# Order of GpSimd's indirect DMAs in the edge stage of a graph layer: pairs of gathers and pairs of scatters in place of single ones

**Profiler page.** The page is one execution under the profiler, slowest core; times in us unless marked ns, Lnnn a source line. Parts: engine busy times, 40 slices in busy tenths (PEclk is TensorE's granted clock), DMA queues, the critical chain, the costliest instruction groups (busy, mean ns, idle before and its releaser), DMA issues.

```text
span 2745.1 us, 44269 instructions
## 1 busy us (share of the span) xinstructions
PE 2273.4 (83%) x11396; PEld 1778.6 (65%) x11396; DVE 1763.3 (64%) x4489; ACT 1637.6 (60%) x2694; POOL 2042.1 (74%) x1600
## 2 busy tenths in 40 slices
PE   5888878888888888888888888888888888888737
PEld 4666666666766766666666666666666676676624
DVE  5566766666666666666666666666666666666556
ACT  5766656656656666565565565565565565565436
POOL 0278888888888888888888888888888888888720
PEclk9988888888888888888888888888888888888868
DMA  7877666666666666666666666666666666666563
GB/s 250 240 145 133 133 135 133 136 133 130 127 124 121 124 124 123 121 126 123 121 124 124 124 121 125 123 122 122 125 123 122 124 124 123 122 126 115 96 178 144
DMA packets 258492, 364.44 MB, mean 133 GB/s; under 512 B 66208, under 2 KB 173664, under 8 KB 258464
## 3 DMA queue, kind: packets, MB, share of 16 engines
q0 software_dynamic: 153360, 218.34, 47.0%
q1 hardware_dynamic: 103168, 138.77, 17.5%
q10 hardware_dynamic: 1936, 7.01, 0.6%
HBM read 234.32 MB, written 129.64 MB: 133 GB/s over the span
## 4 chain that ended last, share of the span: by engine, by line
issue 38%; POOL 30%; PE 13%; DMA 10%; ACT 4%; DVE 3%; POOLq 1%; SPq 1%; ACTq 0%; DVEq 0%
POOL agg L531 17%; POOL work L511 13%; DMA agg<-work,target 7%; PE z3a L826 3%; PE z L778 2%; PE z3b L826 2%; PE z2a L791 1%; ACT L594 1%; PE z2b L791 1%; DMA x_sb<-x 1%; ACT work L661 1%; ACT work L594 1%; DMA work<-env_d 1%; POOLq L316 1%; PE cps L814 1%
## 5 line engine op out<-in xcount | busy, mean ns | idle before, releaser
L531 POOL DMA_INDIRECT agg<-work,target x784 | 1244.8, 1588 | 247.1 <-issue 229.9
L511 POOL DMA_INDIRECT work<-hn_tab,dst_c x784 | 783.3, 999 | 314.1 <-issue 233.1
L791 PE MATMUL z2a<-a_p,w_p 64*128 64x512 f32 x588 | 244.9, 534 | 349.7 <-DVE a_p L1032 346.1
L826 PE MATMUL z3a<-a_p,f_p 128*128 128x512 f32 x1176 | 485.5, 562 | 0.0
L826 PEld LDWEIGHTS z3a<-a_p,f_p 128*128 128x128 f32 x1176 | 290.5, 254 | 189.5 <-issue 133.1
L1019 DVE TENSOR_TENSOR target<-is_dup,src_c 128x8 int32<-128x8 f32 x98 | 16.4, 168 | 594.8 <-DMA agg<-work,target 594.7
L791 PEld LDWEIGHTS z2a<-a_p,w_p 64*128 64x128 f32 x588 | 121.8, 238 | 397.3 <-DVE a_p L1032 365.9
L843 PE MATMUL wa<-f_p,a_p 128*128 128x256 f32 x2352 | 353.3, 296 | 0.0
L843 PE MATMUL wb<-f_p,a_p 128*128 128x256 f32 x2352 | 351.7, 295 | 0.0
L644 ACT ACTIVATE a_p<-z2a,b_sb 128x512 fp32r<-128x512 f32 x196 | 135.0, 689 | 362.9 <-PE z2a L791 362.4
L826 PE MATMUL z3b<-a_p,f_p 128*128 128x512 f32 x1176 | 314.9, 404 | 0.0
(11 more groups left out here) (168 smaller groups left out, 4036.0 us busy)
## 6 DMA issues: line engine op xcount, KB each, us to landing
src_r_all<-src_rows SPq DMA_DIRECT2D x196, 256.0 KB, 4.1
work<-dist SPq DMA_DIRECT2D x196, 128.0 KB
work<-env_d SPq DMA_DIRECT2D x196, 128.0 KB
work<-agg SPq DMA_DIRECT2D x20, 640.0 KB, 5.2
work<-hn_tab,dst_c POOLq DMA_INDIRECT x784, 3.7
agg<-work,target POOLq DMA_INDIRECT x784
x_sb<-x SPq DMA_DIRECT2D x10, 640.0 KB, 6.1
agg<-own SPq DMA_DIRECT2D x10, 640.0 KB, 4.6
```

Source lines behind the costliest of these rows:

```text
L511: pool.indirect_dma_start(out=hn_g[q][j // 2][:, (j % 2) * HID:(j % 2 + 1) * HID], out_offset=None, in_=hn_tab, in_offset=bass.IndirectOff ...
L531: pool.indirect_dma_start(out=agg[i], out_offset=bass.IndirectOffsetOnAxis(ap=target[q][:, j:j + 1], axis=0), in_=summed[q][j // 2][:, (j ...
L791: i = nc.tensor.matmul(z2[m][:], w23_p[wi][part, m * P:(m + 1) * P], a1_p[q][ai][part, :], start=term == 0, stop=term == 2)
L826: i = nc.tensor.matmul(z3[m][:], f2_p[wi][:, kk, m * P:(m + 1) * P], a2_p[c1][ai][:, kk, :], start=kk + term == 0, stop=kk + term == 3)
```

**Starting point.**

| | before |
|---|---|
| time, median of 3 runs | 2747.0 us (2744.26 to 2747.53) |
| the profiled execution: time, span | 2746.97 us, 2745.1 us |
| GpSimd (POOL) busy | 2042.1 us, 74% of the span |
| TensorE (PE) busy | 2273.4 us, 83%, mean granted clock 0.845 |
| VectorE (DVE) busy | 1763.3 us, 64% |
| ScalarE (ACT) busy | 1637.6 us, 60% |
| gathers, L511 | 784, mean 999 ns |
| scatters, L531 | 784, mean 1588 ns |
| queue of the indirect DMAs (q0) | 218.34 MB, 47.0% of 16 DMA engines |

**Task.**

```python
h = relu(layernorm(x))
rbf = exp(-0.5 * ((d[:, None] - centers) / (abs(widths) + EPS_W)) ** 2)
r = rbf * env[:, None]
r = silu(r @ rbf_w1 + rbf_b1) @ rbf_w2 + rbf_b2
W = silu(r @ filt_w1 + filt_b1)
W = silu(W @ filt_w2 + filt_b2) @ filt_w3 + filt_b3      # a filter for each edge
msg = (h[dst] @ node_w + node_b) * W
agg = segment_sum(msg, src, num_segments=6250)
hh = h + agg
out = layernorm(hh) * ln_g + ln_b
result = x + out * sigmoid(out @ gate_w + gate_b)
```

**Change tried.** In each superchunk GpSimd's order is gather 0, gather 1, scatter 0, scatter 1, gather 2, gather 3, scatter 2, scatter 3, and so on, in place of gather 0, scatter 0, gather 1, scatter 1. The instructions, their waits and their buffers stay as they are.

```diff
             def superchunk(s, n, q):
                 if exists(s, N_SUPER):
                     pool.wait_ge(dst_in[q], 16 * (n + 1))
-                for j in range(8):
-                    if exists(s, N_SUPER):
-                        if j % 2 == 0:
-                            wait_past(pool, msg_ready, s * 4 - 8 + j // 2 + 1)
-                            if not isinstance(s, int):
-                                pool.sem_inc(pool_pass, 1)
-                        gather(s, n, q, j)
-                    if exists(s - 2, N_SUPER):
-                        scatter(s - 2, n - 1, q, j)
+                for first in range(0, 8, 2):
+                    for j in range(first, first + 2):
+                        if exists(s, N_SUPER):
+                            if j % 2 == 0:
+                                wait_past(pool, msg_ready, s * 4 - 8 + j // 2 + 1)
+                                if not isinstance(s, int):
+                                    pool.sem_inc(pool_pass, 1)
+                            gather(s, n, q, j)
+                    for j in range(first, first + 2):
+                        if exists(s - 2, N_SUPER):
+                            scatter(s - 2, n - 1, q, j)
```

**Effect.** Slower: a run takes 1.4% more time than it did.

The changed kernel takes 2785.05 us (2783.05 to 2785.75) against 2746.58 us beside it: slower by 38.5 us, ratio 1.014, 95% interval 1.0123 to 1.0158. The forecast was 2727 us and a faster kernel.

What follows compares the result with a forecast made beforehand. The prediction took GpSimd to set the pace in the edge stage, 2493 us of the span. Fewer switches would save 23 us, of which it took 20: from 2747 to 2727 us, range 2712 to 2752.

Steps and rivals of the forecast that it cites:

- GpSimd bounds the edge stage: Edge stage: GpSimd sets the pace, 3.18 us per gather and scatter, 784 of each, 2493 us of the span.
- An instruction costs more after one of the other kind: GpSimd's edge stage: gathers take 1.00 us alternating against 0.95 in a row, scatters 1.58 against 1.54 to 1.55.
- The change halves the switches, so it saves 0.06 us a group: Each group of four: second gather saves 0.04 us, second scatter 0.02; 384 x 0.06 = 23 us gained.
- The landings leave 1.7 us to spare, so they do not bind: Scatters into one table need 4.6 us between them and stay near 6.3 us apart, so about 1.7 us is spare.
- The forecast's own way to a slower kernel: Two gathers delay a scatter's landing past the spare time: 98 x 0.6 = 59 us, about 2800 us; slower had chance 0.12.

**Why the prediction was wrong.**

The main cause: GpSimd sets the pace of the edge stage, and in pairs it is busy longer with the same instructions. Its two kinds of indirect DMA were busy 34.3 us longer in a span that grew by 37.4 us. With four tables of sums in place of two, where no scatter waited for a landing beyond the usual gap of 0.30 us, pairs still cost 33.3 us (2772.72 against 2739.42). The order gather, scatter, scatter, gather, which has the same neighbours at other places, took 2779.52 us.

- **GpSimd bounds the edge stage.** This step held. Two gathers and two scatters grew from 6.36 to 6.44 us with their gaps; 384 such groups x 0.08 = 31 us. With four tables and groups of four gathers and four scatters, GpSimd was busy 13.2 us less with the two kinds than when it alternated, and the time fell by 13.0 us. The time followed GpSimd's durations in both directions.
- **An instruction costs more after one of the other kind.** Right, and GpSimd's gathers and scatters with the whole layer left out show it: 0.95 and 1.55 us in long runs, 1.02 and 1.57 to 1.58 us alternating. The Trainium skill, "DMA: Bandwidth & Descriptors", section "Anatomy of one DMA — SWDGE (gpsimd) path", calls descriptor generation "small, variable". Where GpSimd's busy time is read as that generation, the traces here agree that it is variable and not that it is small: at 1.0 and 1.6 us for 128 rows it fills 74% of the span before.
- **The change halves the switches, so it saves 0.06 us a group.** This step failed, in its size and its sign. It took the extra over a long run as a fixed price for each switch, gone from the second instruction on, with prices read at the start and the end, where one kind runs alone. In the traces of before and after the extra per four instructions was 2 x 0.05 + 0.03 + 0.02 = 0.15 us alternating and 0.07 + 0.03 + 0.07 + 0.05 = 0.22 us in pairs. In pairs a switch costs more than twice as much as in single order, and the cost lasts into the second instruction. Half the switches at more than twice the price gave 384 x 0.07 = 27 us of loss, not 23 us of gain. With four and four the price per switch stayed near that of the pairs (0.11 us where they had 0.11), and only then did fewer switches win.
- **The landings leave 1.7 us to spare, so they do not bind.** This held. From 200 to 2600 us no wait for a landing ahead of a scatter was longer than the gap; over the whole kernel the scatters' idle time grew by 2.2 us. Four tables, which take that wait away, recovered 5 of the 38.5 us at most. The forecast's own way to a slower kernel, two gathers pushing a landing past the spare time for 59 us, is thus not what made it slower; that the forecast gave a slower kernel some chance was right for another reason.
- **The rest.** Of the 34.3 us of busy time, 27 are the usual durations above. The other 7 stand in instructions that now and then take longer than usual, in both kernels: the longest scatter took 1.83 us before and 2.10 after, the longest gather 1.1 and 1.4. Why these are longer is not known. Idle time ahead of the scatters adds 2.2 us and that ahead of the gathers 2.7, most of it the wait for the node stage's table before the edge stage begins; the rest of the span was some 2 us shorter.

Not settled: what makes the difference between the orders. The pairs took the same durations with nothing in flight and no other engine at work, so these need nothing but the sequence on GpSimd itself; whether its code or its data is the reason was not tried. The cheaper alternation of the whole kernel is another matter: gathers take 1.00 us there and 1.02 with the layer left out. That kernel has no loop and uses other rows and buffers, and none of this was varied. With the durations that GpSimd showed there, the change would cost 0.01 to 0.04 us a group in place of 0.07, 4 to 15 us by this estimate. So GpSimd alone shows the sign of the loss, and only the whole kernel shows its full size.

**What to carry to other kernels.**

Where GpSimd issues indirect DMAs back to back and sets the pace, its instruction durations are the kernel's time, and 0.02 us on each of 1568 is 31 us, about 1%. Price a new order by a trace of that very order, not by the two ends of a run in which one kind is alone: a cost that lasts beyond its neighbour doesn't halve when the switches halve. In the chain and in the waits, count how much of a releaser's total is the gap that was there before; here a share of DMA that went from 10% to 25% was worth 5 us at most.

**What the runs showed of the hardware.**

- GpSimd alone, 128 rows of 1 KB: a gather takes 0.95 us and a scatter with addition 1.55 us in a long run. Behind two or more of the other kind the first takes 1.02 and 1.62 us, the second 0.98 and 1.57 to 1.61, the third 0.95 and 1.55 to 1.57.
- The cost depends on both kinds' runs. One gather and four scatters in turn pay about 0.11 us over the long-run prices in each round (1.02, 1.58, 1.56, 1.55, 1.55), four and four about 0.21 (1.02, 0.98, 0.95, 0.95, 1.62, 1.57 to 1.59, 1.55 to 1.57, 1.55 to 1.57).
- From the second round of an order on, the gathers' durations repeat to 0.01 us and the scatters' to about 0.03 us, whether the last transfer has landed (gaps of 2.4 to 3.2 us) or up to eight of a kind may be in flight.
- Back to back, each indirect DMA stands behind a gap of 0.30 us on GpSimd, whichever of the two kinds came before it. Behind a small MEMSET the gap was 0.69 us.
